# Gated cross-attention and mixture-of-experts block: tokens and context loaded feature-major, first layer norm folded into the projection, inverse roots by Ln, Exp and one Newton step

## The edit

The host hands in x and ctx_1024 a second time, feature-major, and the kernel loads four tiles of both at a time into `xc_in`, so the two transposes on TensorE, the normalised tile `xn` and the loads of single context tiles are gone. The layer norm of x is folded: its mean into Wq, which one matmul with `centre` (identity minus 1/128) takes out of the columns, its scale into the epsilon of the q norm, eps * (var + eps). The q and k inverse roots become Ln and Exp(-0.5 ...) on ScalarE with a Newton step of five small GpSimd operations. The low part of tokens and context moves from VectorE to GpSimd; the residual's bias is added on GpSimd beforehand, so that VectorE adds the attention output to x in one operation. Tanh runs at the start, ahead of one table choice for Ln and Exp. Three buffers of the later stage move into the space of the used weights.

```diff
...
+        xc_in = sb("xc_in", [P, 2, 2, CK * P])
...
+        def token_columns(t):
+            at = t % CK * P
+            return xc_in[:, t // CK % 2, :, at:at + P], 32 * (t // CK // 2 + 1)
+
+        def eps_of(n, t):
+            return eps_q[:, t % 4:t % 4 + 1] if n == 0 else eps[:, 1, 0:1]
...
+            def load_tokens(c):
+                for n, src in enumerate((xT, ctxT)):
+                    sp.dma_start(xc_in[:, c % 2, n, :], src[:, c * CK * P:(c + 1) * CK * P]).then_inc(c_loaded[c % 2], 16)
+
             for n, w in enumerate((wqT, wkT, wvT)):
                 sp.dma_start(w_raw[:, n, :], w).then_inc(w_in[n], 16)
-                if n < 2:
-                    sp.dma_start(c_in[:, n, :], ctx_v[:, n, :]).then_inc(c_loaded[n], 16)
-
-            for n, src in enumerate((g_xattn, g_ffn)):
-                sp.dma_start(gates[:, n:n + 1], src.rearrange("(a n) -> a n", a=1).partition_broadcast(P).rearrange("p a n -> p (a n)")).then_inc(const_in, 16)
+                if n == 1:
+                    load_tokens(0)
...
-            with sp.Fori(0, TILES // 2 - 1) as i:
-                for half in range(2):
-                    sp.compute_val(2 * i + (half + 2))
-                    wait_apart(sp, xt_done, 2 * i + (half + 1))
-                    sp.dma_start(c_in[:, half, :], ctx_v[:, bass.ds(2 * i + (half + 2), 1), :].rearrange("p a d -> p (a d)")
-                                 ).then_inc(c_loaded[half], 16)
+            for c in range(1, TILES // CK):
+                if c >= 2:
+                    sp.wait_ge(xlo_ready, CK * (c - 1))
+                load_tokens(c)
...
-            for n, (ready, count) in ((2, (w_in[2], 16)), (0, (w_centred, 1)), (1, (w_centred, 2))):
+            for n, src in enumerate((g_xattn, g_ffn)):
+                sc.dma_start(gates[:, n:n + 1], src.rearrange("(a n) -> a n", a=1).partition_broadcast(P).rearrange("p a n -> p (a n)")).then_inc(gates_in, 16)
+            sc.wait_ge(gates_in, 32)
+            nc.scalar.activation(tg[:, :], gates[:, :], ACT.Tanh).then_inc(tanh_ready, 1)
+            sc.preload_act_table_set("natural_log_exp_and_others")
+            for n, (ready, count) in ((2, (w_in[2], 16)), (0, (w_centred, 2)), (1, (w_centred, 3))):
                 sc.wait_ge(ready, count)
                 nc.scalar.activation(w_hi[:, n, :], w_raw[:, n, :], ACT.Copy).then_inc(w_hi_ready, 1)
...
-                    sc.wait_ge(xt_done, s + 3)
-                    nc.scalar.activation(xc_hi[:, par, :, :].rearrange("p a n -> p (a n)"), ps[6][:, 0:256], ACT.Copy).then_inc(xhi_ready, 1)
+                    tokens, loaded = token_columns(s + 2)
+                    sc.wait_ge(c_loaded[(s + 2) // CK % 2], loaded)
+                    if has(k):
+                        sc.wait_ge(v_done, 2 * s + 2)
+                    nc.scalar.activation(xc_hi[:, par, :, :], tokens, ACT.Copy).then_inc(xhi_ready, 1)
...
+                def inverse_root(n):
+                    sc.wait_ge(ss_ready, 2 * s + 3 + n)
+                    if n == 0:
+                        sc.wait_ge(epsq_ready, s + 2)
+                    nc.scalar.activation(ln_var[:, n, :], ss[:, n, :], ACT.Ln, bias=eps_of(n, s + 1)).then_inc(ln_done, 1)
+                    sc.wait_ge(ln_done, 2 * s + 3 + n)
+                    if k >= 0:
+                        sc.wait_ge(rstd_ready, 2 * s + 1 + n)
+                    nc.scalar.activation(root[:, n, :], ln_var[:, n, :], ACT.Exp, scale=-0.5).then_inc(root_ready, 1)
+
+                if has(k + 1):
+                    inverse_root(0)
                 if has(k - 1):
...
                 if has(k - 1):
                     attention_output(1)
                 if has(k + 1):
+                    inverse_root(1)
 
...
+            gp_.wait_ge(ident_ready, 1)
+            nc.gpsimd.tensor_scalar(centre[:, :], ident[:, :], -1.0 / P, None, ALU.add).then_inc(centre_ready, 1)
...
-                    nc.gpsimd.tensor_tensor(xv_eps[:, :], mv[:, 1:2], eps[:, 0, 0:1], ALU.add).then_inc(xve_ready, 1)
-                    gp_.wait_ge(xve_ready, s + 4)
-                    nc.gpsimd.tensor_tensor(x_rstd[:, :], xv_eps[:, :], expo[:, 0, 0:1], ALU.pow).then_inc(xrs_ready, 1)
+                    nc.gpsimd.tensor_scalar(eps_of(0, s + 3), mv[:, (s + 3) % 2, 1:2], LN_EPS, LN_EPS, ALU.add, ALU.mult).then_inc(epsq_ready, 1)
+                if has(k + 2):
+
+                    gp_.wait_ge(xhi_ready, s + 3)
+                    nc.gpsimd.tensor_tensor(xc_lo[:, par, :, :], token_columns(s + 2)[0], xc_hi[:, par, :, :].bitcast(F32),
+                                            ALU.subtract).then_inc(xlo_ready, 1)
...
+                        done = 4 * (2 * s + 2 + n)
                         gp_.wait_ge(ss_ready, 2 * s + (3 + n))
-                        nc.gpsimd.tensor_tensor(var_eps[:, n, :], ss[:, n, :], eps[:, n, :], ALU.add).then_inc(ve_ready, 1)
-                        gp_.wait_ge(ve_ready, 2 * s + (3 + n))
-                        nc.gpsimd.tensor_tensor(rstd[:, n, :], var_eps[:, n, :], expo[:, n, :], ALU.pow).then_inc(rstd_ready, 1)
+                        if n == 0:
+                            gp_.wait_ge(epsq_ready, s + 2)
+                        nc.gpsimd.tensor_scalar(var_eps[:, n, :], ss[:, n, :], eps_of(n, s + 1), None, ALU.add).then_inc(nw_step, 1)
+                        gp_.wait_ge(root_ready, 2 * s + (3 + n))
+                        nc.gpsimd.tensor_tensor(newton[:, n, :], root[:, n, :], root[:, n, :], ALU.mult).then_inc(nw_step, 1)
+                        gp_.wait_ge(nw_step, done + 2)
+                        nc.gpsimd.tensor_tensor(newton[:, n, :], newton[:, n, :], var_eps[:, n, :], ALU.mult).then_inc(nw_step, 1)
+                        gp_.wait_ge(nw_step, done + 3)
+                        nc.gpsimd.tensor_scalar(newton[:, n, :], newton[:, n, :], -0.5, 1.5, ALU.mult, ALU.add).then_inc(nw_step, 1)
+                        gp_.wait_ge(nw_step, done + 4)
+                        nc.gpsimd.tensor_tensor(rstd[:, n, :], root[:, n, :], newton[:, n, :], ALU.mult).then_inc(rstd_ready, 1)
...
+                if has(k - 1):
+
+                    gp_.wait_ge(tgbu_ready, 1)
+                    gp_.wait_ge(bn_done, s)
+                    nc.gpsimd.tensor_tensor(x_res[:, s - 1, :], x_res[:, s - 1, :], tgbu[:, :], ALU.add).then_inc(xp_ready, 1)
...
+                heads = HEADS // 2
+                for j in range(2):
+                    ve.wait_ge(wc_done, j + 1)
+                    nc.vector.tensor_reduce(w_mean[:, 0, j * heads:(j + 1) * heads], ps[j][:, :].rearrange("p (h d) -> p h d", h=heads), AX.X, ALU.add).then_inc(w_step, 1)
+                ve.wait_ge(w_in[1], 16)
+                nc.vector.tensor_reduce(w_mean[:, 1, :], w_raw[:, 1, :].rearrange("p (h d) -> p h d", h=HEADS), AX.X, ALU.add).then_inc(w_step, 1)
+                ve.wait_ge(w_step, 3)
                 nc.vector.tensor_scalar(w_mean[:, :, :], w_mean[:, :, :], 1.0 / HD, None, ALU.mult).then_inc(w_step, 1)
-                ve.wait_ge(w_step, 3)
-                for n in range(2):
-                    wv_ = w_raw[:, n, :].rearrange("p (h d) -> p h d", h=HEADS)
-                    nc.vector.tensor_tensor(wv_, wv_, w_mean[:, n, :].unsqueeze(2).to_broadcast([P, HEADS, HD]), ALU.subtract).then_inc(w_centred, 1)
+                ve.wait_ge(w_step, 4)
+                for j in range(2):
+                    nc.vector.tensor_tensor(w_raw[:, 0, j * 512:(j + 1) * 512].rearrange("p (h d) -> p h d", h=heads),
+                                            ps[j][:, :].rearrange("p (h d) -> p h d", h=heads),
+                                            w_mean[:, 0, j * heads:(j + 1) * heads].unsqueeze(2).to_broadcast([P, heads, HD]), ALU.subtract).then_inc(w_centred, 1)
+                wk_ = w_raw[:, 1, :].rearrange("p (h d) -> p h d", h=HEADS)
+                nc.vector.tensor_tensor(wk_, wk_, w_mean[:, 1, :].unsqueeze(2).to_broadcast([P, HEADS, HD]), ALU.subtract).then_inc(w_centred, 1)
                 for n in range(2):
                     ve.wait_ge(w_hi_ready, n + 2)
-                    ve.wait_ge(w_centred, n + 1)
+                    ve.wait_ge(w_centred, n + 2)
                     nc.vector.tensor_tensor(w_lo[:, n, :], w_raw[:, n, :], w_hi[:, n, :].bitcast(F32), ALU.subtract).then_inc(w_ready, 1)
...
-                if has(k + 2):
-
-                    ve.wait_ge(xhi_ready, s + 3)
-                    nc.vector.tensor_tensor(xc_lo[:, par, :, :].rearrange("p a n -> p (a n)"), ps[6][:, 0:256],
-                                            xc_hi[:, par, :, :].rearrange("p a n -> p (a n)").bitcast(F32), ALU.subtract).then_inc(xlo_ready, 1)
...
-                    nc.vector.scalar_tensor_tensor(y_tmp[:, :], ps[7][:, 0:D], tg[:, 0:1], tgbu[:, :], ALU.mult, ALU.add).then_inc(y_read, 1)
+                    ve.wait_ge(xp_ready, s - 1)
+                    nc.vector.scalar_tensor_tensor(x_res[:, s - 2, :], ps[7][:, 0:D], tg[:, 0:1], x_res[:, s - 2, :], ALU.mult, ALU.add).then_inc(y_read, 1)
...
```

(122 more changed lines are left out.)

## The program it belongs to

```python
def layernorm(x, w, b):                  # eps 1e-5; the layer norm of x itself has no w and b
    mu, var = mean(x), mean((x - mu)**2)
    return (x - mu) * rsqrt(var + 1e-5) * w + b

# x, ctx_1024: (64, 64, 128) f32, 64 batches of 64 tokens; 16 heads of 64
def xattn(emb, context):
    q, k, v = emb @ Wq.T, context @ Wk.T, context @ Wv.T     # split in heads
    q, k = layernorm(q, qn_w, qn_b), layernorm(k, kn_w, kn_b)  # per head, over 64
    p = softmax(q @ k.T / 8)
    return (p @ v) @ Wu.T + bu

x = x + tanh(g_xattn) * xattn(layernorm(x), ctx_1024)
x = x + tanh(g_ffn) * moe(layernorm(x))  # 8 experts, top 2, and a shared expert; hidden 512
```

## Where the time went without the edit

| what | value |
|---|---|
| median of 3 runs | 807.98 us (807.52 to 809.84) |
| the profiled execution | 806.87 us, span 805.1 us |
| busy, share of the span | PE 84%, PEld 74%, DVE 68%, POOL 58%, ACT 54% |
| 200 to 400 us (attention, steady) | PE busy 196.12 us, DVE 168.92, POOL 145.09, ACT 135.46; granted clock 1.00 |
| 0 to 20 us, 20 to 40 us, 40 to 60 us | PE busy 3.55, 13.93, 16.43 us |
| 460 to 480 us, 480 to 500 us (attention drains) | PE busy 17.16, 10.27 us |
| one step of the loop (from y matmul to y matmul, L922) | 13.87 us |

### One profiled run, no edit

The page is one execution under the profiler, slowest core; times in us unless marked ns, Lnnn a source line. Parts: engine busy times, 40 slices in busy tenths (PEclk is TensorE's granted clock), DMA queues, the critical chain, the costliest instruction groups (busy, mean ns, idle before and its releaser), DMA issues.

```text
span 805.1 us, 20629 instructions
## 1 busy us (share of the span) xinstructions
PE 679.2 (84%) x7762; PEld 597.2 (74%) x7762; DVE 545.5 (68%) x1315; ACT 435.3 (54%) x835; POOL 468.1 (58%) x487
## 2 busy tenths in 40 slices
PE   1687999999999999999999975977782599999960
PEld 1566888888888888888888865866662499999860
DVE  6656888888888888888888765666555254444427
ACT  2544766666666767666666752444231345545425
POOL 3563677686777777776867743345536255545540
PEclk9988999999999999999999997978876699999995
DMA  6143000000000000000000003001103322222219
GB/s 198 35 160 88 5 5 8 6 8 6 8 5 9 5 9 5 5 9 6 8 6 2 2 2 73 24 30 37 39 30 77 66 76 74 78 72 72 70 62 295
DMA packets 43855, 35.75 MB, mean 44 GB/s; under 512 B 5377, under 2 KB 37905, under 8 KB 43761
## 3 DMA queue, kind: packets, MB, share of 16 engines
q1 hardware_dynamic: 34912, 19.33, 9.0%
q0 software_dynamic: 4720, 9.89, 3.9%
q10 hardware_dynamic: 4128, 5.25, 2.4%
HBM read 21.04 MB, written 13.42 MB: 43 GB/s over the span
## 4 chain that ended last, share of the span: by engine, by line
PE 64%; DVE 12%; ACT 9%; issue 4%; another core or an unknown queue 4%; POOL 3%; DMA 2%; ACTq 1%; SPq 1%; DVEq 0%; POOLq 0%
PE ps L972 8%; PE ps L1076 8%; PE ps L922 7%; PE ps L893 7%; PE ps L876 5%; PE ps L878 5%; PE ps L877 5%; PE ps L985 4%; ACT spo L382 4%; PE ps L956 4%; ACT prob L389 4%; PE ps L1062 3%; PE ps L1064 2%; PE ps L1063 2%
## 5 line engine op out<-in xcount | busy, mean ns | idle before, releaser
L510 POOL TENSOR_TENSOR rstd<-var_eps,expo 128x16 f32<-128x16 f32 x64 | 186.3, 2911 | 5.0
L358 ACT ACTIVATE qk_T<-ps,lnw 128x512 f32<-128x512 f32 x128 | 96.5, 785 | 62.0 <-PE ps L893 61.8
L553 POOL DMA_INDIRECT results<-spo,xs_ix x78 | 75.0, 962 | 78.4 <-DVE spo L856 63.3
L536 POOL DMA_INDIRECT routed<-w_raw,slot x64 | 62.0, 969 | 69.5 <-issue 51.9
L441 ACT ACTIVATE qk_T<-ps,b_cols 128x256 f32<-128x256 f32 x156 | 61.6, 474 | 67.7 <-PE ps L1064 66.4
L876 PE MATMUL ps<-w_hi,xc_hi 128*128 128x512 f32 x192 | 92.1, 479 | 1.2 <-DVE prob L643 1.2
L664 DVE TENSOR_TENSOR wide<-ps,rstd 128x512 f32<-128x512 f32 x128 | 84.5, 683 | 9.6 <-POOL rstd L510 9.5
L893 PE MATMUL ps<-ident,wide 128*128 128x128 f32 x512 | 75.3, 282 | 12.6 <-DVE xc_lo L580 12.1
L508 POOL TENSOR_TENSOR var_eps<-ss,eps 128x16 f32<-128x16 f32 x64 | 14.0, 219 | 119.3 <-DVE ss L630 119.3
L630 DVE TENSOR_REDUCE ss<-wide 128x16 f32<-128x1024 f32 x64 | 77.5, 1210 | 4.9 <-ACT wide L366 3.2
L893 PEld LDWEIGHTS ps<-ident,wide 128*128 128x128 f32 x512 | 63.4, 146 | 23.0 <-issue 9.7
(11 more groups left out here) (169 smaller groups left out, 1524.3 us busy)
## 6 DMA issues: line engine op xcount, KB each, us to landing
v_sb<-routed SPq DMA_DIRECT2D x39, 129.0 KB
c_in<-in_ctx SPq DMA_DIRECT2D x32, 64.0 KB, 1.8
w_raw<-in_L_ffn_W ACTq DMA_DIRECT2D x1, 2048.0 KB, 8.5
wide<-results SPq DMA_DIRECT2D x8, 256.0 KB, 4.5
w_raw<-results SPq DMA_DIRECT2D x8, 256.0 KB, 5.0
out_x<-x_res SPq DMA_DIRECT2D x8, 256.0 KB, 4.4
results<-spo,xs_ix POOLq DMA_INDIRECT x78
routed<-w_raw,slot POOLq DMA_INDIRECT x64
```

Source lines behind the costliest of these rows:

```text
L358: nc.scalar.activation(qk_T[:, n, 4 * j:4 * j + 4, :].rearrange("p a n -> p (a n)"), ps[6 + j][:, :], ACT.Identity, bias=lnw[:, 2 * n + 1: ...
L510: nc.gpsimd.tensor_tensor(rstd[:, n, :], var_eps[:, n, :], expo[:, n, :], ALU.pow).then_inc(rstd_ready, 1)
L553: gp_.indirect_dma_start(out=results[:, :], out_offset=bass.IndirectOffsetOnAxis(ap=xs_ix[:, b4, a:a + 1], axis=0), in_=yb[:, b4, a, :], i ...
```

## On the chip

Slower: a run takes 11.0% more time than it did.

The changed kernel takes 900.3 us (median of 10 runs, 893.46 to 901.5) against 809.87 us before (10 runs): the ratio is 1.110, 95% interval 1.107 to 1.113. It is slower by 11%. The profiled execution has a span of 895.0 us (805.1 us before).

A forecast was written before the change was run, and what follows sets the result against it. TensorE and one detour (values matmul, eviction, exponential, second eviction, y matmul) were taken to bound the 13.87 us loop, unchanged. Gains at the start (1, 1.2, 1.7, 0.4 us) and drain (1.2, 0.3 us) sum to 5.8 us: 802 us, 795 to 808.

The forecast's parts named there:

- the two ends of the attention stage: Start and drain, where the pipeline isn't full: all of the forecast gain, 5.8 us in sum.
- steady loop: Loop of 13.87 us per step, end set by TensorE and one detour: 28 steady steps give 0 us.
- ScalarE's four small operations: New operations in each step of the loop, claimed to fall beside waits for TensorE.
- The rival named in the prediction: Table swaps delay probability evictions beyond 1.27 us slack, say 0.5 us a tile: 16 us more, 818 us; slower had 0.14.
- The transposes that left TensorE: Inside the loop's detour; without them TensorE waits longer at the same place, before the y matmul: 0 us.
- The first projection: At the start: layer norm and transposes leave the chain, Wq's centring gains a matmul and PSUM reads: net 1 us earlier.
- The inverse root: At the start: the 2.93 us power becomes Ln, Exp and four GpSimd operations, an estimated 1.7 us: saves 1.2 us.
- Query transposes: At the start: no longer wait for the low part at 41.35 us, data ready at 40.0 us: 1.7 us gained.
- the drain: End of the attention stage: the last power saves 1.2 us, the separate residual addition 0.3 us.

## Looking back

### Why the prediction was wrong

The forecast was 802 us (795 to 808), a gain of 6 us from the two ends of the attention stage with a steady loop that stays as it is. Measured were 900.3 us.

**The step that failed.** The prediction held that the steady loop gains and loses nothing, because what VectorE and GpSimd save is off the path. It priced what the change takes away, and of the added work it weighed only ScalarE's four small operations, which it put beside waits for TensorE. GpSimd's new operations it put at nothing without a reason, and among them is one on the path of the residual: the addition of the bias to a tile. That addition takes 0.45 us, and its inputs are there long before: the tile was loaded at the start, and its statistics were taken in earlier steps. But in GpSimd's program it stands behind the scaling of the probabilities of the tile that follows, 1.90 us, and the trace has the two in this order, at 316.29 and 314.43 us. That scaling needs the later tile's softmax, whose sums are ready only while TensorE is already at the y matmul of the earlier tile (312.18 to 314.2 us), and GpSimd comes to it right behind its inverse roots. VectorE's residual operation then waits 2.46 us for the addition, and TensorE's second half of the query transposes, which reuses the bank, 1.92 us, in every step of the loop.

**The main cause, shown.** With that one addition moved to the head of GpSimd's step, and all the rest of the change kept, the kernel took 804.76 us, 0.991 of the time before (0.989 to 0.994), in steps of 13.92 us. With that addition, in its late place, and the residual operation that waits for it put into the kernel before, and nothing else, it took 903.59 us (812.96 before, ratio 1.111). Both directions agree, so the 11% are the place of this addition.

**How a wait of 1.9 us costs 3.2 us a tile.** The loop's 28 steps grew by 90.2 us. All steps grew from 13.87 to at least 16.05 us: 28 x 2.18 = 61 us. (The last matmul ahead of the wait and the transposes behind it start 2.31 us apart, against 0.23 us with the addition moved early: 2.1 of the 2.18 us.) In 18 of them another 1.63 us came on top, 29 us. There the granted clock fell: in the changed kernel TensorE sits idle to 317.25 us, and from 318.0 to 321.4 us it runs at 0.50 of full speed, the lower of its two levels, 1.2 GHz; 1.00 follows. The rows show that stretch (busy us and instructions by engine, granted clock, DMA share, GB/s) and the same operation at both levels, 8 transposes in 1.04 us and in 1.91 us:

```profile
318.00:321.40 3.40, 3.40 (x14) 2.92 (x13) 1.77 (x4) 3.12 (x5) 1.22 (x3) 0.50 0.27 79
```

```profile
302.39 1.04 PE L939 MATMUL ps<-ident,wide 128*128 128x128 f32 x8
...
318.80 1.91 PE L939 MATMUL ps<-ident,wide 128*128 128x128 f32 x8
```

With the wait filled by 16 useless transposes in each tile, VectorE's wait itself stayed, all steps took 16.06 us at a granted clock of 1.00, and the time fell to 871.36 us, 28.9 us below the changed kernel (29.1 us in the 28 steps of the profiled executions): the share of the clock, measured by itself. That TensorE's gate halves the clock after idle time and opens it with activity is what the Trainium skill says ("TensorE: Matmul & The Clock Gate", What's actually happening); this trace agrees in the two levels, 0.50 and 1.00. Why the clock fell in 18 of 28 steps, though each has the same wait, no run here shows.

**Ln, Exp and Newton are not the cause.** With the inverse roots taken by GpSimd's power again and the addition left in its late place the kernel took 900.34 us, no different from 900.3. The rival named in the prediction, table swaps between ScalarE's functions, did not come either: from 8.5 to 592 us no table load stands in the trace, and Exp follows Ln by 0.03 us:

```profile
305.81 0.35 ACT L386 ACTIVATE ln_var<-ss,eps_q 128x16 f32<-128x16 f32 x1
306.19 0.22 ACT L390 ACTIVATE root<-ln_var 128x16 f32<-128x16 f32 x1
```

The Trainium skill ("ScalarE: Activation LUTs", Table sets: the hidden batching unit) says that one set holds both exp and ln, so that the pair needs one load; the trace agrees, with a single load of 1.28 us, at 7.21 us, behind Tanh at the start and for the whole attention stage.

**What held.** The transposes that left TensorE give the steady loop nothing: with the addition moved early, the y matmul waits 0.57 us for ScalarE's second eviction instead of 0.26, and the step is 13.92 us instead of 13.87. The way probabilities times values, eviction, exponential, eviction, y matmul sets that part of the step, and the transposes lay beside it.

**What was off at the ends.** The forecast gain of 6 us was to come from there: 4.3 us at the start and 1.5 us where the attention stage drains. The first projection was forecast 1 us earlier and came 3.3 us later (20.71 against 17.45 us): the centring matmul waits for Wq to land (6.79 us), takes 3.77 us, and the means are read from PSUM after it; 1.6 us of the delay is a single VectorE operation on the means, told under the last heading. The inverse root saved about 1.2 us there, as forecast (1.74 us from Ln to the last Newton operation against 2.93). Query transposes that no longer wait for the low part were forecast 1.7 us earlier and started 1.5 us earlier (40.39 against 41.85 us). From there to the second tile's probability scaling (54.23 against 58.26 us) it took 13.84 us instead of 16.41, which nobody forecast: in the kernel before, behind an idle time of 2.92 us, the granted clock is 0.50 from 42 to 46 us, in the changed kernel 1.00. No run changed that alone. The first transposes of both, before and changed:

```profile
41.85 1.09 PE L893 MATMUL ps<-ident,wide 128*128 128x128 f32 x4 [2.92 <-DVE xc_lo L580]
```

```profile
40.39 0.66 PE L939 MATMUL ps<-ident,wide 128*128 128x128 f32 x4 [1.36 <-DVE wide L705]
```

In the drain no gain shows. With the addition early, what follows the 31st tile takes 1.1 us longer than before, and the clock is in it: the last y matmul took 2.02 us before and 3.41 us here, at a granted clock of 0.50 from 484 to 486 us:

```profile
486.11 2.02 PE L922 MATMUL ps<-wu_sb,spo 128*128 128x128 f32 x16 [0.79 <-ACT spo L382]
```

```profile
482.24 3.41 PE L958 MATMUL ps<-wu_sb,spo 128*128 128x128 f32 x16 [0.79 <-ACT spo L408]
```

With the addition early, the loop begins 4.85 us sooner than before, loses 1.0 us over 28 steps and 1.1 us behind them; the profiled executions then differ by 2.8 us (802.3 against 805.1), while the runs side by side differ by 8.2 us (804.76 against 812.96). The other 5.4 us are not placed: the profiled execution of the kernel before, at 806.87 us, was itself 6.1 us faster than the median of its runs beside this one. That 804.76 us lie inside the forecast range is thus in part luck: the terms missed in both directions, and the clock, which the sum didn't hold, moved both ends.

### What to carry to other kernels

When a change hands an operation to another engine, find where it stands in that engine's order, and what the operation ahead of it waits for; a free engine (here GpSimd, 58% busy) and an operation of 0.45 us say nothing about when it will be done. An operation whose inputs are early belongs ahead of the one that waits for late data. A wait on TensorE is to be priced with the clock that may fall behind it: here 1.6 us more, in 18 of 28 steps, for 1.9 us of idle time beside 0.56 us earlier in the step.

### What was not expected of the hardware

After idle time of 1.92 us, with another 0.56 us earlier in the same step, the granted clock fell to 0.50 (318.0 to 321.4 us), but only in some steps: 18 of 28 here, 14 of 28 with the addition alone put into the kernel before (a wait of 2.16 us), 11 of 28 with the power put back into the changed kernel (2.24 us). Work without use in the wait (16 transposes in 1.91 us) made the kernel 28.9 us faster.

At the start, VectorE's scaling of the weight means took 0.18 us in the kernel before and 1.81 us in the changed one, where it runs beside GpSimd's subtraction for Wv:

```profile
7.87 0.18 DVE L566 TENSOR_SCALAR w_mean<-w_mean 128x32 f32<-128x32 f32 x1
```

```profile
12.01 2.34 POOL L535 TENSOR_TENSOR w_lo<-w_raw,w_hi 128x1024 fp32r<-128x1024 f32 x1 [6.27 <-ACT w_hi L345]
...
12.57 1.81 DVE L615 TENSOR_SCALAR w_mean<-w_mean 128x32 f32<-128x32 f32 x1
```

In all four profiles with this start (the changed kernel, the addition early, the power back, the wait filled) it took 1.72 to 2.04 us and ended 0.03 to 0.04 us after that subtraction, so it seems to be held until GpSimd is done; no run moved the one away from the other, and the cause is not shown.
